# Edge convolution: transfers over 125 rows in two parts, search blocks of 160 edges, a ring of 18 chunks, clears in rows of 10,000 bytes

## The edit

Every transfer that spans 125 rows (`dst`, `x` twice, both tables, the output) is issued as rows 0 to 111 and rows 112 to 124. `BLOCK` goes from 320 to 160 (20 samples for each of 125 rows instead of 10) and the ring of blocks from 23 to 28; the comparisons of the samples become three operations with broadcast operands instead of 30. The ring of gathered chunks goes from 13 to 18, and 14 instead of 10 are gathered ahead of the scatter. A clear writes 10,000 bytes of each partition from one source row of that length, instead of twice 5,000 bytes from a repeated row.

```diff
-    RING = 13
+    RING = 18
+    SPRAY = 112
-    BLOCK = 320
+    BLOCK = 160
-    BLK_RING = 23
+    BLK_RING = 28
-    ZW, ZREP = 1250, 2
-    ZEROS = TILES * C // (ZW * ZREP)
+    ZW = 2500
+    ZEROS = TILES * C // ZW
-    PREFIX = 10
+    PREFIX = 14
+        zero_rows = rows[:, PREFIX:RING, :].rearrange("p s w -> p (s w)")[:, 0:ZW]
+        ROW_PARTS = ((0, SPRAY), (SPRAY, NP))
-            sp.dma_start(dst_rows[0:NP, :], dst.rearrange("(p k) -> p k", p=NP)).then_inc(samples_loaded, 16)
+            for a, b in ROW_PARTS:
+                sp.dma_start(dst_rows[a:b, :], dst.rearrange("(p k) -> p k", p=NP)[a:b, :]).then_inc(samples_loaded, 16)
-                sp.dma_start(xs[0:NP, q * PJ:(q + 1) * PJ, :],
-                             x_nodes[:, q * PJ:(q + 1) * PJ, :]).then_inc(x_loaded[q], 16)
+                for a, b in ROW_PARTS:
+                    sp.dma_start(xs[a:b, q * PJ:(q + 1) * PJ, :],
+                                 x_nodes[a:b, q * PJ:(q + 1) * PJ, :]).then_inc(x_loaded[q], 16)
...
-                sp.dma_start(a_lanes[:, z * ZW * ZREP:(z + 1) * ZW * ZREP].rearrange("p (r w) -> p r w", w=ZW),
-                             zero_row).then_inc(zeros_stored[z % ZQ], 16)
+                sp.dma_start(a_lanes[:, z * ZW:(z + 1) * ZW], zero_rows).then_inc(zeros_stored[z % ZQ], 16)
...
-                        act.dma_start(b_nodes[:, q * PJ:(q + 1) * PJ, :],
-                                      xs[0:NP, q * PJ:(q + 1) * PJ, :]).then_inc(b_stored, 16)
+                        for r, s in ROW_PARTS:
+                            act.dma_start(b_nodes[r:s, q * PJ:(q + 1) * PJ, :],
+                                          xs[r:s, q * PJ:(q + 1) * PJ, :]).then_inc(b_stored, 16)
...
-            act.dma_start(a_nodes, a_rows[0:NP, :, :]).then_inc(a_stored, 16)
+            for r, s in ROW_PARTS:
+                act.dma_start(a_nodes[r:s, :, :], a_rows[r:s, :, :]).then_inc(a_stored, 16)
...
-            nc.vector.memset(state[:, :, :], 0.0).then_inc(zero_row_set, 1)
+            nc.vector.memset(zero_rows, 0.0).then_inc(zero_row_set, 1)
-            for m in range(SCOLS):
-                last = nc.vector.tensor_scalar(above[0:NP, m, 0:NP], base[0:NP, 0:NP], smp[0:NP, 0, m:m + 1], None, ALU.is_gt)
-            link(last)
+            link(nc.vector.tensor_tensor(above[0:NP, :, 0:NP], nodes(base, NP), samples(0, NP), ALU.is_gt))
```

More of the change, by code:

```diff
@@ L23, in edge_conv @@
     CHUNK = 12
-    RING = 13
-    ITERS = TILES // (CHUNK * RING)
-    CHUNKS = ITERS * RING
+    RING = 18
+    CHUNKS = TILES // CHUNK
     TAIL = TILES - CHUNKS * CHUNK
@@ L44, in edge_conv @@
     AE_RING = 2
-    ZW, ZREP = 1250, 2
-    ZEROS = TILES * C // (ZW * ZREP)
+    ZW = 2500
+    ZEROS = TILES * C // ZW
+    assert ZEROS * ZW == TILES * C
     ZQ = 4
@@ L309, in _ @@
             sp.dma_start(dst_all[:, 1:], dst_lanes).then_inc(dst_loaded, 16)
-            zero_row = state[:, :, :].rearrange("p s w -> p (s w)")[:, 0:ZW].rearrange(
-                "p (r w) -> p r w", r=1).to_broadcast((P, ZREP, ZW))
             sp.wait_ge(zero_row_set, 1)
@@ L339, in _ @@
             sp.wait_ge(head_stored, 16)
-            sp.dma_start(xs[0:NP, :, :], x_nodes).then_inc(x_again, 16)
+            for a, b in ROW_PARTS:
+                sp.dma_start(xs[a:b, :, :], x_nodes[a:b, :, :]).then_inc(x_again, 16)
             for g in range(NJ // BATCH):
                 sp.wait_ge(out_ready, g + 1)
-                sp.dma_start(out_nodes[:, g * BATCH:(g + 1) * BATCH, :],
-                             a_rows[0:NP, g * BATCH:(g + 1) * BATCH, :]).then_inc(out_stored, 16)
-            sp.wait_ge(out_stored, 16 * (NJ // BATCH))
+                for a, b in ROW_PARTS:
+                    sp.dma_start(out_nodes[a:b, g * BATCH:(g + 1) * BATCH, :],
+                                 a_rows[a:b, g * BATCH:(g + 1) * BATCH, :]).then_inc(out_stored, 16)
+            sp.wait_ge(out_stored, 32 * (NJ // BATCH))
         @block.gpsimd
@@ L389, in _ @@
             search(0, SEARCHES)
-            pool.wait_ge(b_stored, 16 * PIECES)
+            pool.wait_ge(b_stored, 32 * PIECES)
             for c in range(PREFIX):
@@ L404, in _ @@
             pool.wait_ge(lane_idx_ready, 1)
-            pool.wait_ge(a_stored, 16)
+            pool.wait_ge(a_stored, 32)
             nc.gpsimd.indirect_dma_start(
@@ L508, in _ @@
             act.wait_ge(a_ready, NJ // 4)
-            act.dma_start(a_nodes, a_rows[0:NP, :, :]).then_inc(a_stored, 16)
-            act.wait_ge(b_stored, 16 * PIECES)
+            for r, s in ROW_PARTS:
+                act.dma_start(a_nodes[r:s, :, :], a_rows[r:s, :, :]).then_inc(a_stored, 16)
+            act.wait_ge(b_stored, 32 * PIECES)
             act.wait_ge(page_left, 1)
@@ L741, in _, with nodes, samples @@
             link(nc.vector.tensor_scalar(base[:, :], rank[:, 0:P], float(NJ), None, ALU.mult))
-            dve.wait_ge(samples_loaded, 16)
+            dve.wait_ge(samples_loaded, 32)
             link(nc.vector.tensor_copy(smp[0:NP, 0, :], smp_i[0:NP, :]))
-            for m in range(SCOLS):
-                last = nc.vector.tensor_scalar(above[0:NP, m, 0:NP], base[0:NP, 0:NP], smp[0:NP, 0, m:m + 1], None, ALU.is_gt)
-            link(last)
+            def nodes(values, n):
+                return values[0:NP, 0:n].rearrange("p (o n) -> p o n", o=1).to_broadcast((NP, SCOLS, n))
+            def samples(k, n):
+                return smp[0:NP, k, :].rearrange("p (m o) -> p m o", o=1).to_broadcast((NP, SCOLS, n))
+            link(nc.vector.tensor_tensor(above[0:NP, :, 0:NP], nodes(base, NP), samples(0, NP), ALU.is_gt))
             link(nc.vector.tensor_reduce(smp[0:NP, 1, :], above[0:NP, :, 0:NP], AX_X, ALU.add))
@@ L750, in _ @@
                                                 ALU.mult, ALU.add))
[L751 to L755, removed]
+            nc.vector.tensor_tensor(inside[0:NP, :, 0:NP], nodes(rank, NP), samples(2, NP), ALU.is_equal)
+            nc.vector.tensor_tensor(column[0:NP, :, :], nodes(rank, SEARCHES), samples(3, SEARCHES),
+                                    ALU.is_gt).then_inc(samples_marked, 1)
             dve.wait_ge(pool_const, 3)
@@ L769, in centre @@
             def centre(q):
-                dve.wait_ge(x_loaded[q], 16)
+                dve.wait_ge(x_loaded[q], 32)
                 s = stat[0:NP, q, :, :]
@@ L996, in _ @@
             nc.vector.tensor_tensor(head_new[:, :], head[:, :], ps_s[:, 2 * P:2 * P + C], ALU.max).then_inc(head_ready, 1)
-            dve.wait_ge(x_again, 16)
+            dve.wait_ge(x_again, 32)
             for g in range(NJ // BATCH):
```

## The program it belongs to

```python
# x: 12500 x 64 f32; src, dst: 400000 node numbers, sorted by dst
def layer(x, src, dst, W1, b1, W2, b2):
    h0 = jnp.maximum(layernorm(x), 0.0)
    x_i, x_j = h0[dst], h0[src]
    feat = jnp.concatenate([x_i, x_j - x_i], axis=-1)
    h = jnp.maximum(feat @ W1 + b1, 0.0) @ W2 + b2
    out = jax.ops.segment_max(h, dst, num_segments=x.shape[0])
    return x + jnp.where(jnp.isneginf(out), 0.0, out)
```

## Baseline

| | before |
|---|---|
| time, median of 3 | 4230.56 us (4229.76 to 4232.2) |
| the profiled execution | 4223.48 us, its span 4221.7 us |
| GpSimd (POOL) busy | 3095.1 us, 73% |
| TensorE (PE) busy | 2867.8 us, 68% |
| VectorE (DVE) busy | 2406.6 us, 57% |
| ScalarE (ACT) busy | 860.6 us, 20% |
| the chain that ended last | POOL 63%, issue 20%, DMA 9%, PE 6% |
| HBM read, written | 230.94 MB, 217.71 MB |

### One profiled run, no edit

How to read it: one execution, slowest core, us unless ns; L and a number is a source line. 1 busy time by engine, 2 the same in 40 slices (tenths; PEclk the granted TensorE clock), 3 DMA queues, 4 the chain that set the end, 5 groups by cost and what they waited for, 6 DMA issues and landing times.

```text
span 4221.7 us, 46810 instructions
## 1 busy us (share of the span) xinstructions
PE 2867.8 (68%) x14374; PEld 1616.3 (38%) x14631; DVE 2406.6 (57%) x7616; ACT 860.6 (20%) x3260; POOL 3095.1 (73%) x3189
## 2 busy tenths in 40 slices
PE   3200079997777777777777777787777777877720
PEld 2100045554444444444444444444444444444410
DVE  5110068876666666666666666666666666666631
ACT  4520022221212121222221212212121212121200
POOL 5770777777777777777777777777777777777767
PEclk8555589999999999999999999999999999999955
DMA  7898033332222222222222222222222222222231
GB/s 282 290 400 349 25 90 106 105 96 83 83 82 83 82 83 84 81 86 80 86 79 87 80 85 82 85 83 83 80 86 80 87 82 83 82 83 82 82 87 46
DMA packets 208628, 451.75 MB, mean 107 GB/s; under 512 B 61437, under 2 KB 64490, under 8 KB 207874
## 3 DMA queue, kind: packets, MB, share of 16 engines
q1 hardware_dynamic: 64722, 219.22, 15.4%
q0 software_dynamic: 103312, 117.39, 11.5%
q10 hardware_dynamic: 40343, 112.13, 6.8%
HBM read 230.94 MB, written 217.71 MB: 106 GB/s over the span
## 4 chain that ended last, share of the span: by engine, by line
POOL 63%; issue 20%; DMA 9%; PE 6%; SPq 1%; DVE 0%; POOLq 0%; ACT 0%; ACTq 0%; DVEq 0%
POOL rows L376 58%; DMA a_edges<-state 9%; PE ps_g L672 5%; POOL a_rows L432 2%; POOL a_edges L399 2%; PE ps_m L691 1%; SPq L298 0%; PE ps_t L682 0%; SPq L318 0%; DVE state L905 0%; SPq L303 0%; DVE a_fill L877 0%; SPq L309 0%; DMA a_fill<-a_edges 0%; POOLq L399 0%
## 5 line engine op out<-in xcount | busy, mean ns | idle before, releaser
L376 POOL DMA_INDIRECT rows<-b_table,src_idx x2868 | 2783.1, 970 | 874.0 <-issue 873.4
L672 PE MATMUL ps_g<-shared,dst_all 128*128 128x512 bf16 x9252 | 2161.1, 389 | 147.6 <-DVE dst_all L934 140.2
L672 PEld LDWEIGHTS ps_g<-shared,dst_all 128*128 128x128 bf16 x9509 | 936.0, 101 | 1210.4 <-DVE dst_all L934 141.3
L877 DVE SCALAR_TENSOR_TENSOR a_fill<-a_fill,keep 128x64 f32<-128x64 f32 x3125 | 874.0, 280 | 154.6 <-DMA a_fill<-a_edges 135.3
L891 DVE TENSOR_TENSOR rows<-rows,a_fill 128x512 f32<-128x512 f32 (+1 forms) x521 | 270.4, 560 | 1139.8 <-DMA rows<-b_table,src_idx 1139.8
L905 DVE SCALAR_TENSOR_TENSOR state<-state,keep,ps_m 128x64 f32<-128x64 f32 x3125 | 862.6, 276 | 63.8 <-PE ps_m L691 44.2
L691 PE MATMUL ps_m<-w_diag,zt 128*128 128x128 f32 x3126 | 505.2, 322 | 550.9 <-ACT zt L557 547.3
L691 PEld LDWEIGHTS ps_m<-w_diag,zt 128*128 128x128 f32 x3126 | 451.5, 226 | 667.5 <-ACT zt L557 658.5
L535 ACT ACTIVATE dst_all<-ident_h,key_octet 128x128 f16<-128x128 f16 x257 | 102.7, 400 | 2506.5 <-DVE state L905 2506.2
L545 ACT ACTIVATE dst_all<-ps_g,dst_all 128x64 f32<-128x64 f32 x2056 | 448.5, 344 | 0.0
L682 PE MATMUL ps_t<-ident,rows 128*128 128x128 f32 x1563 | 216.2, 275 | 280.0 <-DVE rows L891 279.9
(11 more groups left out here) (116 smaller groups left out, 467.3 us busy)
## 6 DMA issues: line engine op xcount, KB each, us to landing
a_edges<-state SPq DMA_DIRECT2D x80, 1250.0 KB, 13.9
a_fill<-a_edges SPq DMA_DIRECT2D x260, 384.0 KB
states<-state ACTq DMA_DIRECT2D x260, 384.0 KB, 2.4
rows<-b_table,src_idx POOLq DMA_INDIRECT x2868, 2.4
shared<-in_x_dram SPq DMA_DIRECT2D x5, 625.0 KB
b_table<-shared ACTq DMA_DIRECT2D x5, 625.0 KB
a_table<-a_rows ACTq DMA_DIRECT2D x1, 3125.0 KB
shared<-in_x_dram SPq DMA_DIRECT2D x1, 3125.0 KB
```

The costliest lines, as they stand in the source:

```text
L376: nc.gpsimd.indirect_dma_start(out=rows[:, c % RING, t * C:(t + 1) * C], out_offset=None, in_=b_table, in_offset=at(src_idx[:, q % SRC_RIN ...
L672: last = nc.tensor.matmul(ps_g[:, half, :], key_is[:, half, g, :], table[:, g, t, :], start=(g, t) == (0, 0), stop=g == PAGES - 1)
L877: nc.vector.scalar_tensor_tensor(here, before, flag(c, 0, t), here, ALU.mult, ALU.add).then_inc(fill_step, 1)
```

## On the chip

New time over old: 0.9728, so faster.

| | before | after |
|---|---|---|
| time, median of 8 runs | 4230.16 us (4225.57 to 4232.85) | 4115.12 us (4109.45 to 4118.47) |
| ratio, 95% interval | | 0.9728 (0.9718 to 0.9739), faster |
| the profiled execution | 4223.48 us, span 4221.7 us | 4110.60 us, span 4108.8 us |
| GpSimd (POOL) busy | 3095.1 us, 73% | 3090.7 us, 75% |
| TensorE (PE) busy | 2867.8 us, 68% | 2861.3 us, 70% |

A forecast was written before the change was run, and what follows sets the result against it. GpSimd was taken to bound the kernel: 4230.6 - 56 (early gathers) - 59 (earlier scatter) - 1 (last store) = 4115 us, between 4092 and 4150 in 8 of 10; faster 0.97, same 0.01, slower 0.02.

The forecast's parts named there:

- The hoisted gathers: Before the scatter on GpSimd: four more early chunks, 44 gathers x 1.275 = 56 us, fit the idle gap: minus 56 us.
- The scatter: After the clears: starts at 355 instead of 414 us, with clears ending near 355 and GpSimd's own floor at 351: minus 59 us.
- The forecast's own terms for the clears: Clears before the scatter: 20 us less by smaller search blocks, 40 less by splitting, 4 more by added gathers; end near 355.
- where the 125-row transfers cost time: Clears from 132 us on, during 125-row stores: 51 us lost in two groups of four; spreading the transfers regains 40.
- The search: Before the first gather: ends about 152 us instead of 167 or so, by fewer ring stalls and an earlier start.
- The 157 early gathers: On GpSimd between search and scatter: counted as 158 gathers x 1.26 = 199 us, so GpSimd's floor is 351.
- The smaller blocks: Search blocks, while the clears run: 8 MB less to move, 20 us at 401 GB/s.
- The feared loss by rows of 10,000 bytes: Clears: longer rows move worse; at 25 us per four clears they end near 547, time 4307 us; slower 0.02.
- The last store: At the end of the kernel: a shorter last store gives 1 us.
- The ring of 18 in the loop: In the loop: changes nothing, as GpSimd never waited long for a slot.

## Looking back

### Why the prediction was right, and where its steps missed

The forecast was 4115 us for a kernel that took 4230, and 4115.12 us were measured. The mechanism held; that the number fits to 0.1 us is luck, since single executions lay between 4109 and 4118 us and the two main terms, 56 and 59 us in the forecast, came out as 58.4 and 54.5. The main cause is that the order of GpSimd's queue sets the end, and that the change removed 102 us in which that queue stood idle before the scatter, waiting for the clears of `a_edges`. It did so from both sides: 44 more gathers were moved into the gap, and the gap's end came sooner. The other runs that are named below were taken on two other chips, where the changed kernel took 4074.16 us and the kernel before 4183.41 and 4184.79 us. The idle time ahead of the scatters fell from 131.9 to 30.5 us, all of which is issue time.

- **The hoisted gathers, forecast at 56 us (44 x 1.275).** Confirmed. From the start of the scatter to the end, the span got 58.4 us shorter. With 10 chunks ahead again and all else as changed, that part took 57.3 us more, and the kernel 41 us more; some 17 us came back, because the scatter could then start at 342.5 instead of 360.7 us.
- **The scatter, forecast to start at 355 instead of 414 us (59 us).** It started at 360.4 instead of 414.9: 54.5 us. The forecast had the clears end at 355 and GpSimd free at 351. It was the other way round: the clears ended at 344 and GpSimd was free at 360. Both sizes were off by 9 to 11 us, in opposite directions, and that the later of the two came out 5 us from the forecast is luck. The forecast's own terms for the clears, 414 - 20 - 40 + 4, also give 358 us and not 355.
- **The step that failed: where the 125-row transfers cost time.** The forecast counted 51 us as lost in the stretch from 132 us on, in which two groups of four clears took 30.5 and 45.8 us, put it down to the stores of the tables, and gave 40 of the 51 to the split. The split alone, in the kernel before, was worth 48.0 us, but most of it arose elsewhere. Its clears were 32 us ahead when the first were waited for, at 51 us in the kernel before, and no store of a table had been issued by then (the first came at 79.4 us, with the split at 64.3). The lead was 46 us after twelve clears, 55 after 24, and 49 at the last, so the stretch from 132 us on gave about 10 us. Two groups of four from 109 us on still took 21.2 and 39.0 us with the split, though the engines were busy throughout from 130 to 169 us (share 1.00, 355 GB/s): the bytes of the tables and the search have to be moved in either form. The part at the start, which the forecast did not name, came from the loads: the issue of one whole `x` load took 17.41 us of the queue that issues the clears too, and the first clear was issued at 33.5 instead of 7.9 us. The size came out near because a missing term stood against an oversized one.
- **The search, forecast to end at 152 us.** The first gather was issued at 162.6 (before: 170.0, where the forecast read some 167). The waits for a block buffer fell from 15.8 to 5.5 us, but only one of the 24 before, of 8.8 us, was longer than the 0.3 us that lie between any two of these reads; the other 23, and all 18 after, are that ordinary gap. So the larger ring had 8.5 us to give, where the forecast counted on 15 from it and an earlier start together. And the search did not start earlier: at 29.5 against 29.0 us. With the split alone it starts at 23.3 us; the changed kernel gives those 6 us away again. Against the split alone, from the first comparison of the samples to the last, VectorE takes 11.0 instead of 7.8 us, as there are 20 samples per partition with blocks of 160 edges, then waits 4.5 instead of 2.3 us for TensorE's counts, and it starts 1.0 us later, behind the clearing of a longer zero row (2.1 instead of 1.3 us). The 157 early gathers took 197.8 us, forecast at 199.
- **The smaller blocks, forecast at 20 us of the clears.** With blocks of 320 edges again and 10 chunks ahead, so that the scatter waited for the clears, the scatter came 20.6 us later and the time was 16.8 us longer than with blocks of 160 and 10 chunks ahead.
- **The feared loss by rows of 10,000 bytes.** It did not come. With rows of 5,000 bytes the clears ended 6.5 us later, a gain of the long rows that the forecast's sum does not hold, and the time was the same within the 4 us by which single executions differ, as 16 us of slack lay ahead of the scatter.
- **The last store, forecast at 1 us.** Nothing: from the end of VectorE's last addition to the end of the span it took 5.9 us before and 6.0 after.
- **The ring of 18 in the loop, forecast at nothing.** GpSimd waited 0.6 us for TensorE before and 1.2 us after, in 2868 gathers. No run varies the ring alone; it has to be longer here, since the zero row of 10,000 bytes lies in the four slots behind the 14 chunks gathered ahead. TensorE's share of the chain that ended last rose from 6 to 12%, so how many more gathers could be moved ahead before TensorE sets the end is open.

The parts do not add up as if each stood alone: once GpSimd has work until 360 us, the 46 us by which the split brings the clears' end forward are worth only 30.4 (whole transfers in the changed kernel: 4104.55 against 4074.16 us). Some 12 us of these would be lost even without the clears, as GpSimd's own work before the scatter ended at 373 instead of 361 us with the whole transfers. In the kernel before, where the wait was open, the same edit was worth 48.0.

The split's effect is shown; why a whole transfer is slow is seen only in its outline, since no view here has single DMA engines: from 13 to 21 us, when only whole loads of `dst` and `x` were under way in the kernel before, the engines' share was 0.31 at 131 GB/s, and over the first 34 us it was 0.40 whole and 0.97 split, at 128 and 278 GB/s. The Trainium skill, "DMA: Bandwidth & Descriptors", section "Why a DMA increments its semaphore by 16 and not by 1", says that a transfer uses the largest number of engines up to 16 that divides the outermost dimension of both its sides. By that rule 125 rows get 5 engines, 112 rows 16 and 13 rows 13. The trace agrees: 5 of 16 is a share of 0.31, which is what the 8 us show, and their 131 GB/s are about a third of the 401 to 416 seen when all engines are busy.

### What to carry to other kernels

Find the queue that sets the end and look for its longest wait; work that needs nothing from what it waits for can be put into the wait, and is then taken off the end one for one, until the wait is full. Beyond that point a sooner end of what was waited for is worth nothing, so give both dates, the one of the wait's end and the one of the queue's own work, before adding gains up. Look at how busy the DMA engines are in the first microseconds too: the few 125-row loads here, at a third of the rate, also held up the clears that were issued behind them.

### What the runs showed of the hardware

- The same kernel took 4230 us on one chip and 4183 to 4185 on two others. The gathers' median was 944 ns on all, but their mean was 968 to 970 ns on the first, over the two kernels, and 956 to 959 on the others, over all six runs; for the changed kernel, 968 against 957, that is 34 us over 2868 gathers. Why some chips have more of the long ones (up to 1.48 us) is open.
- A second transfer for the last 13 rows cost next to nothing: the ten issues for `x` took 0.3 to 0.5 us each, where four of the five whole ones took 0.3 to 1.4 us and the last 17.41 us.
